# Cross-attention over 16 batches: gamma and variance loaded and turned by themselves, ahead of the context

## The diff under test

Gamma and variance get two loads of their own, which are the first on the two DMA-issuing engines, a tile of their own (in a region of `x_sb[1]` that is overwritten later) and a transpose of their own on TensorE. The chain for the scale reads them straight from PSUM and runs to its end before VectorE's first context transpose. The square root on ScalarE comes ahead of the context's conversion. The six other vectors are loaded behind both halves of the context; their transpose comes behind the fifth chunk's first products, and VectorE copies them out behind the last context transpose. The parts of the first context are dealt out to the two issuing engines in another way.

```diff
+        norm_rows = x_sb[1][0:2 * KC, 3, 0:P]
-        VECTORS = (w_b, bn_gamma, bn_beta, bn_mean, bn_var, theta_b, phi_b, g_b)
+        VECTORS = (w_b, bn_beta, bn_mean, theta_b, phi_b, g_b)
...
# SyncE
-            load_first_ctx(sp, (0, 2), 0)
-            load_vectors(sp, range(0, 4))
-            load_first_ctx(sp, (0, 2), 1)
+            sp.dma_start(norm_rows[KC:2 * KC, :], bn_var.rearrange("(m p) -> m p", p=P)).then_inc(in_norm, 16)
+            load_first_ctx(sp, (0, 1), 0)
+            load_first_ctx(sp, (0, 1), 1)
+            load_vectors(sp, range(0, 3))
...
# ScalarE
-            load_first_ctx(act, (1, 3), 0)
-            load_vectors(act, range(4, 8))
-            load_first_ctx(act, (1, 3), 1)
+            act.dma_start(norm_rows[0:KC, :], bn_gamma.rearrange("(m p) -> m p", p=P)).then_inc(in_norm, 16)
+            load_first_ctx(act, (2, 3), 0)
             act.wait_ge(ident_done, 2)
             nc.scalar.activation(tmp[:, 7, :], ident[:, 0:KC], ACT.Sqrt)
+            load_first_ctx(act, (2, 3), 1)
+            act.wait_ge(vec_step, 1)
+            nc.scalar.activation(tmp[:, 1, :], tmp[:, 0, :], ACT.Sqrt).then_inc(root_done, 1)
+            load_vectors(act, range(3, 6))
             hi(ident_r[:, :], ident[:, :], ident_r_made)
             for c in range(CH):
                 ctx_hi(0, c)
-                if c == 3:
-                    act.wait_ge(vec_step, 2)
-                    nc.scalar.activation(tmp[:, 1, :], tmp[:, 0, :], ACT.Sqrt).then_inc(root_done, 1)
...
             act.wait_ge(ones_done, 1)
+            act.wait_ge(vec_taken, 1)
...
# VectorE
+            gamma_, var_ = NORM_BANK[:, 0:KC], NORM_BANK[:, KC:2 * KC]
-            dve.wait_ge(in_first[0], 16 * QT)
-            for c in range(RING):
-                transpose_chunk(0, c)
-            dve.wait_ge(vec_turned, 1)
-            chain(nc.vector.tensor_copy(vec_cols[:, :], wbank[3][:, 0:5 * KC + 3 * KI]))
+            dve.wait_ge(norm_turned, 1)
             chain(nc.vector.tensor_scalar(ve, var_, EPS, None, ALU.add))
-            dve.wait_ge(in_first[1], 16 * QT)
-            transpose_chunk(0, 4)
             dve.wait_ge(root_done, 1)
             chain(nc.vector.reciprocal(r0, root))
-            transpose_chunk(0, 5)
             chain(nc.vector.tensor_tensor(r2, r0, r0, ALU.mult))
-            transpose_chunk(0, 6)
             chain(nc.vector.tensor_tensor(r3, r2, ve, ALU.mult))
-            transpose_chunk(0, 7)
             chain(nc.vector.tensor_scalar(r4, r3, -0.5, 1.5, ALU.mult, ALU.add))
             chain(nc.vector.tensor_tensor(r2, r0, r4, ALU.mult))
             chain(nc.vector.tensor_tensor(r0, r2, gamma_, ALU.mult))
             nc.vector.tensor_scalar(scale[:, :], r0, 1.0 / N, None, ALU.mult).then_inc(scale_made, 1)
+            for h in range(2):
+                dve.wait_ge(in_first[h], 16 * QT)
+                for c in range(RING):
+                    transpose_chunk(0, h * RING + c)
+            dve.wait_ge(vec_turned, 1)
+            nc.vector.tensor_copy(vec_cols[:, :], VEC_BANK[:, 0:3 * KC + 3 * KI]).then_inc(vec_taken, 1)
...
# TensorE
+            def turn_norm():
+                pe.wait_ge(ident_done, 2)
+                pe.wait_ge(in_norm, 16 * 2)
+                nc.tensor.transpose(NORM_BANK[:, 0:2 * KC], norm_rows, ident[0:2 * KC, 0:2 * KC]).then_inc(norm_turned, 1)
             def turn_vectors():
-                pe.wait_ge(ident_done, 2)
-                pe.wait_ge(in_vec, 16 * 8)
+                pe.wait_ge(in_vec, 16 * len(VECTORS))
+                pe.wait_ge(vec_step, 7)
...
+            turn_norm()
             pe.wait_ge(ident_r_made, 1)
...
                     for c in range(CH):
                         s_chunk(c)
-                        if c == 1:
+                        if c == RING:
                             turn_vectors()
```

More of the change, by code:

```diff
@@ L108, in xattn_kernel @@
         p1 = sb("p1", [P, KI])
-        vec_rows = sb("vec_rows", [5 * KC + 3 * KI, P])
-        vec_cols = sb("vec_cols", [P, 5 * KC + 3 * KI])
-        bt_col, bp_col, bg_col = (vec_cols[:, 5 * KC + i * KI:5 * KC + (i + 1) * KI] for i in range(3))
+        vec_rows = sb("vec_rows", [3 * KC + 3 * KI, P])
+        vec_cols = sb("vec_cols", [P, 3 * KC + 3 * KI])
+        bt_col, bp_col, bg_col = (vec_cols[:, 3 * KC + i * KI:3 * KC + (i + 1) * KI] for i in range(3))
         nbp_col = sb("nbp_col", [P, KI])
@@ L157, in xattn_kernel @@
         W_BANK = [wbank[3], wbank[4]]
+        NORM_BANK = VEC_BANK = wbank[3]
         TP_BANK = [wbank[1], wbank[2], wbank[0], wbank[3]]
@@ L173, in xattn_kernel @@
         vec_step = sem("vec_step")
-        vec_turned = sem("vec_turned")
+        vec_turned, vec_taken = sem("vec_turned"), sem("vec_taken")
+        in_norm, norm_turned = sem("in_norm"), sem("norm_turned")
         root_done, scale_made = sem("root_done"), sem("scale_made")
@@ L487, in transpose_chunk @@
                                     ctx_sb[:, :, 32 * c:32 * c + 32]).then_inc(ctxT_made, 1)
-            wb_, gamma_, beta_, mean_, var_ = (vec_cols[:, i * KC:(i + 1) * KC] for i in range(5))
+            wb_, beta_, mean_ = (vec_cols[:, i * KC:(i + 1) * KC] for i in range(3))
+            gamma_, var_ = NORM_BANK[:, 0:KC], NORM_BANK[:, KC:2 * KC]
             ve, root, r0, r2, r3, r4, wm = (tmp[:, i, :] for i in range(7))
-            dve.wait_ge(in_first[0], 16 * QT)
-            for c in range(RING):
-                transpose_chunk(0, c)
-            dve.wait_ge(vec_turned, 1)
-            chain(nc.vector.tensor_copy(vec_cols[:, :], wbank[3][:, 0:5 * KC + 3 * KI]))
+            dve.wait_ge(norm_turned, 1)
             chain(nc.vector.tensor_scalar(ve, var_, EPS, None, ALU.add))
-            dve.wait_ge(in_first[1], 16 * QT)
-            transpose_chunk(0, 4)
             dve.wait_ge(root_done, 1)
             chain(nc.vector.reciprocal(r0, root))
-            transpose_chunk(0, 5)
             chain(nc.vector.tensor_tensor(r2, r0, r0, ALU.mult))
-            transpose_chunk(0, 6)
             chain(nc.vector.tensor_tensor(r3, r2, ve, ALU.mult))
-            transpose_chunk(0, 7)
             chain(nc.vector.tensor_scalar(r4, r3, -0.5, 1.5, ALU.mult, ALU.add))
@@ L628, in body @@
                 if first(b):
+                    dve.wait_ge(vec_taken, 1)
                     chain(nc.vector.tensor_tensor(wm, wb_, mean_, ALU.subtract))
@@ L667, in mm @@
                 return nc.tensor.matmul(dst, lhsT, rhs, start=start, stop=stop, skip_group_check=True)
+            def turn_norm():
+                pe.wait_ge(ident_done, 2)
+                pe.wait_ge(in_norm, 16 * 2)
+                nc.tensor.transpose(NORM_BANK[:, 0:2 * KC], norm_rows, ident[0:2 * KC, 0:2 * KC]).then_inc(norm_turned, 1)
             def turn_vectors():
-                pe.wait_ge(ident_done, 2)
-                pe.wait_ge(in_vec, 16 * 8)
-                rows = 5 * KC + 3 * KI
-                nc.tensor.transpose(wbank[3][:, 0:rows], vec_rows[:, :], ident[0:rows, 0:rows]).then_inc(vec_turned, 1)
+                pe.wait_ge(in_vec, 16 * len(VECTORS))
+                pe.wait_ge(vec_step, 7)
+                rows = 3 * KC + 3 * KI
+                nc.tensor.transpose(VEC_BANK[:, 0:rows], vec_rows[:, :], ident[0:rows, 0:rows]).then_inc(vec_turned, 1)
             def turn_theta_phi():
@@ L693, in turn_w @@
                     if k == 0:
-                        pe.wait_ge(vec_step, 1)
+                        pe.wait_ge(vec_taken, 1)
                     else:
```

## What the kernel has to compute

```python
g_x = conv1x1(g_w, g_b, x_2).transpose(0, 2, 1)
theta_x = conv1x1(theta_w, theta_b, x).transpose(0, 2, 1)
phi_x = conv1x1(phi_w, phi_b, x_2)
W = einsum('bnc,bcm->bnm', theta_x, phi_x) / phi_x.shape[-1]
y = einsum('bnm,bmc->bnc', W, g_x).transpose(0, 2, 1)
wy = conv1x1(w_w, w_b, y)
inv_std = rsqrt(bn_var + 1e-5)
wy = bn_gamma * (wy - bn_mean) * inv_std + bn_beta
return wy + x
```

## Where the time went without the edit

| | |
|---|---|
| median of 3 runs | 796.55 us (795.48 to 796.59) |
| the profiled execution | 797.28 us, span 795.5 us |
| TensorE matmul busy | 778.5 us, 98% |
| VectorE, ScalarE, GpSimd busy | 524.7, 305.4 and 540.8 us |
| the chain that ended last | PE 96%, DVE 2%, ACT 1%, DMA 1% |

### One profiled run, no edit

One profiled execution on the slowest core, in us unless ns is written; L12 is line 12 of the kernel. 1 busy time (PEld: TensorE's weight loads), 2 busy tenths in 40 slices (PEclk: granted clock), 3 DMA queues, 4 the chain that ended last, 5 costly groups with the idle time before them and its releaser, 6 DMA issues.

```text
span 795.5 us, 11592 instructions
## 1 busy us (share of the span) xinstructions
PE 778.5 (98%) x4045; PEld 665.4 (84%) x4045; DVE 524.7 (66%) x889; ACT 305.4 (38%) x514; POOL 540.8 (68%) x358
## 2 busy tenths in 40 slices
PE   4999999999999999999999999999999999999997
PEld 4688888888888888888888888888888888888886
DVE  3787584857758497584857758497584857758254
ACT  3734442325334143442325334143442325334131
POOL 4969785777857579585777857579585777857500
PEclk9999999999999999999999999999999999999999
DMA  9828255171643707255171633707255171630202
GB/s 235 195 107 211 107 117 201 33 219 67 167 150 73 243 0 211 105 115 201 31 220 65 167 149 73 243 0 211 105 117 200 29 223 64 168 150 1 106 1 105
DMA packets 55127, 103.17 MB, mean 130 GB/s; under 512 B 2474, under 2 KB 37956, under 8 KB 55108
## 3 DMA queue, kind: packets, MB, share of 16 engines
q1 hardware_dynamic: 52976, 101.86, 43.7%
q10 hardware_dynamic: 2132, 1.05, 0.8%
HBM read 69.35 MB, written 33.55 MB: 129 GB/s over the span
## 4 chain that ended last, share of the span: by engine, by line
PE 96%; DVE 2%; ACT 1%; DMA 1%; issue 0%; DVEq 0%; SPq 0%; ACTq 0%
PE wbank L667 56%; PE gbank L667 36%; PE wbank L830 1%; DMA ctx_sb<-in_ctx_dram 1%; PE wbank L708 1%; PE wbank L686 0%; ACT ctxT_hi L340 0%; DVE x_sb L486 0%; PE wbank L714 0%; ACT x_sb L366 0%; DVE ctxT L486 0%; DVE th_lo L583 0%; DVE tmp L509 0%; DVE tmp L508 0%; ACT x_hi L340 0%
## 5 line engine op out<-in xcount | busy, mean ns | idle before, releaser
L286 POOL TENSOR_TENSOR ctxT_lo<-ctxT,ctxT_hi 128x512 fp32r<-128x512 f32 x124 | 167.6, 1353 | 200.1 <-ACT ctxT_hi L340 200.1
L297 POOL TENSOR_TENSOR ctx_sum<-ctx_sum,ctxT 128x512 f32<-128x512 f32 x108 | 163.7, 1516 | 0.2
L315 POOL TENSOR_TENSOR x_lo<-x_sb,x_hi 128x1024 fp32r<-128x1024 f32 x60 | 142.4, 2406 | 0.0
L340 ACT ACTIVATE mt<-wbank 128x512 fp32r<-128x512 f32 x64 | 37.9, 597 | 242.7 <-PE wbank L667 242.7
L657 DVE SCALAR_TENSOR_TENSOR x_sb<-wbank,const,x_sb 128x512 f32<-128x512 f32 x112 | 79.2, 747 | 67.6 <-PE wbank L667 67.6
L667 PE MATMUL wbank<-ctxT_lo,ctxT_hi 128*128 128x512 f32 x512 | 121.0, 392 | 0.0
L518 DVE TENSOR_TENSOR stage<-gbank,mt 128x384 f32<-128x384 f32 x64 | 28.3, 485 | 139.8 <-PE gbank L667 139.7
L667 PEld LDWEIGHTS wbank<-ctxT_lo,ctxT_hi 128*128 128x128 f32 x512 | 95.1, 189 | 18.6 <-POOL ctxT_lo L286 0.2
L340 ACT ACTIVATE ctxT_hi<-ctxT 128x512 fp32r<-128x512 f32 x124 | 76.5, 628 | 87.9 <-DVE ctxT L486 87.9
L667 PE MATMUL gbank<-ctxT_hi 128*128 128x384 f32 (+1 forms) x512 | 80.5, 313 | 10.2 <-ACT ctxT_hi L340 10.2
L667 PEld LDWEIGHTS gbank<-ctxT_hi 128*128 128x128 f32 x512 | 79.8, 191 | 12.0 <-issue 10.2
(11 more groups left out here) (107 smaller groups left out, 1363.3 us busy)
## 6 DMA issues: line engine op xcount, KB each, us to landing
x_sb<-in_x_dram SPq DMA_DIRECT2D x16, 2048.0 KB, 7.8
out_dram<-x_sb SPq DMA_DIRECT2D x64, 512.0 KB, 2.6
ctx_sb<-in_ctx_dram SPq DMA_DIRECT2D x60, 512.0 KB, 8.5
ctx_sb<-in_ctx_dram ACTq DMA_DIRECT2D x4, 256.0 KB, 7.4
ctx_sb<-in_ctx_dram SPq DMA_DIRECT2D x4, 256.0 KB, 7.3
x_sb<-in_L_xattn_w_w_dram SPq DMA_DIRECT2D x1, 512.0 KB, 11.8
stage<-in_L_xattn_theta_w_dram SPq DMA_DIRECT2D x1, 512.0 KB, 12.7
phi_nat<-in_L_xattn_phi_w_dram SPq DMA_DIRECT2D x1, 512.0 KB, 12.8
```

The lines of the kernel that those rows point to most:

```text
L286: nc.gpsimd.tensor_tensor(ctxT_lo[:, c, :], turned_ctx(b, c), f(ctxT_hi[:, c, :]), ALU.subtract).then_inc(sem_, 1)
L297: nc.gpsimd.tensor_tensor(ctx_sum[:, :], ctx_sum[:, :], src, ALU.add).then_inc(ctxT_used, 1)
L315: nc.gpsimd.tensor_tensor(x_lo[:, k, :], x_sb[par][:, k, :], f(x_hi[:, k, :]), ALU.subtract).then_inc(x_lo_made, 1)
L340: nc.scalar.activation(dst, src, ACT.Copy).then_inc(sem_, 1)
```

## Measured

The edit hardly moved the run time (-0.26%).

The changed kernel takes 793.76 us (median of 9 runs, 793.54 to 793.98) against 795.62 us (795.13 to 796.88, 9 runs) in the same comparison: ratio 0.9974, 95% interval 0.9966 to 0.9983. The profiled execution took 793.55 us, with a span of 791.8 us.

What follows compares the result with a forecast made beforehand. Behind batch 0 the kernel was taken as bound by TensorE, so its set-up stall reaches the end. An earlier restart, 0.5 us, plus about 0.5 us of clock gave 1.0 us less: 795.5 us, range 793.9 to 796.9.

Steps and rivals of the forecast that it cites:

- The gain is carried to the end, as TensorE bounds all behind batch 0.: Behind batch 0 TensorE bounds the kernel, so a set-up stall of TensorE, here 1.91 us, is carried to the end.
- ScalarE is late because of the scale.: Before TensorE's restart at 27.04: ScalarE comes late to mt, having waited 2.94 us for the scale, then scaled W.
- The context and all behind it come about 0.3 us later.: At the first loads: the two loads put in front delay the context and everything behind it by some 0.3 us.
- x lands at 23.7 us and leaves a stall of 0.9 us.: x, issued at 6.84, lands at 23.7; x_hi starts near 24.0, not 24.5; TensorE's stall shrinks from 1.9 to about 0.9 us.
- Half of the clock's loss is spared, 0.5 us.: Behind TensorE's stall the granted clock averaged 0.63 over four microseconds, worth up to 1.5 us; about 0.5 us is gained.
- The rival, a scale chain held up by late small loads,: Small loads land late, the chain holds VectorE beyond 10.5, time 797.8 us; slower by over 0.2% had chance 0.07.

## Looking back

### Why the prediction was wrong, and what it had right

The forecast was 795.5 us, 1.0 us below the 796.55 us first measured for the kernel before, in a range of 793.9 to 796.9; the measured time is 793.76 us, 1.86 us below 795.62 us (ratio 0.9974, 0.9966 to 0.9983). So the forecast lay 1.7 us too high. Some 0.9 of that is its starting point, a median of three executions where nine gave 795.62, and 0.8 is a gain forecast too small. The main cause of the outcome is a pair of equal size. The new deal of the first context brings the transfers forward, and the early scale takes away TensorE's stall ahead of its second group of W transposes. With the computing as before and only the new loads, the kernel took 794.57 us; with the new computing and the loads as before, 794.57 us as well; each is 1.05 us below 795.62. Within the loads' share it is the deal that counts: with only the deal put back, the changed kernel took 794.76 us, 1.0 us more.

- **"The gain is carried to the end, as TensorE bounds all behind batch 0."** Right behind batch 0: from TensorE's last `t_block` group to the end of the span every trace has 742.7 to 743.3 us. Wrong within batch 0, where the prediction looked no further than the stall. VectorE's last two parts of `gram_lo` came to lie almost wholly beside GpSimd's `x_lo` and took 4.08 us, against 2.02 and 3.40 in two traces of the kernel before. The step behind them, `low_lo`, then started 1.53 us behind ScalarE's `low_hi`, against 0.53 and 0.83. With one of the two parts moved into idle time that distance was 0.53 us, and the changed kernel took 792.90 us, 0.9 us less. Measured against the second trace of the kernel before, some 0.7 us was given back by the change (1.53 less 0.83); the rest was lost before as well.
- **"ScalarE is late because of the scale."** Right. The chain ended at 5.32 us, before the context came, and with only the loads new, ScalarE still waited 2.95 us for the scale and TensorE 1.70 us for `mt`.
- **"The context and all behind it come about 0.3 us later."** Wrong, and the step that cost most. The sum put the change of the deal at nothing, without a reason. SyncE now loads parts 0 and 1 of the context and ScalarE parts 2 and 3, where they had 0 and 2, and 1 and 3. Each part goes to 32 partitions of its own, so the parts that both queues move first were in partitions 0 to 31 and 32 to 63, and are now in 0 to 31 and 64 to 95. With only that altered in the kernel before, the DMA rate from 4 to 8 us went from 213 to 246 GB/s and the first context transpose from 8.59 to 7.46 us. In time, the old deal put back into the changed kernel cost 1.0 us; the new deal alone brought the kernel before 0.7 us, which is not certain by itself (ratio 0.9992, 0.9982 to 1.0002). The two loads in front cost something only with the new deal: in the changed kernel that transpose starts at 8.00 us, and at 7.31 with the new order and no loads in front. With the old deal and order it starts at 8.41 us behind the two loads, and at 8.68 and 8.59 without them.
- **"x lands at 23.7 us and leaves a stall of 0.9 us."** Wrong. In the changed kernel `x_hi` starts at 21.51 us and no stall is left. Even with the old loads it started at 22.69, and `mt` waited for TensorE's first phase. So 23.7, read from a single trace of the kernel before, was too late even without the deal, by 1 us: with the old loads x was issued at 6.35 us and landed 16.3 us later, while in the trace that the prediction used it was issued at 6.84 and took 16.9. A second trace of the kernel before has 6.67 and 16.6. Why x was sooner in the changed kernel with the old loads stays open.
- **"Half of the clock's loss is spared, 0.5 us."** Not borne out as a term of the median. A second trace of the kernel before had the stall, of 1.10 us, with a granted clock of 1.00 behind it, and a span of 794.0 in place of 795.5 us. The trace that the prediction rested on is of an execution of 797.28 us, against a median of 795.62. The loss is real but comes in about a quarter of the executions: in the kernels that keep the stall, the granted clock averaged over the span was 0.998 in 18 of 75, and in the kernel before such executions took some 0.9 us more than the others. In the kernels without the stall it was so in none of 34. So the loss was not halved but is not seen at all any more, and the median had held almost none of it.
- **The rival, a scale chain held up by late small loads,** did not come: VectorE's first step on the variance started at 2.69 us and its last ended at 5.32.

On the deal, the Trainium skill, page "SBUF — State Buffer", section "Door 1: The DMA port swizzle", states that partitions 32 apart share a DMA port of SBUF and that partitions 64 apart lie on different ones. The trace agrees in direction: parts 32 partitions apart, moved at the same time, went at 213 GB/s, and parts 64 apart at 246, which is 15% more and far from twice as much. The page gives some 218 GB/s as the most that partitions 0 to 63 reach by themselves, and the old deal's 211 to 220 GB/s over four traces lie near it. That the ports are the reason is argued from the rule, and what holds the new deal at 235 to 248 was not tried; shown is only that the deal does it.

On the give-back: a `gram_lo` part of 128x384 took 0.55 us at its fastest, and the two parts, of 128x384 and 128x512, took 4.08 us together beside GpSimd. The same page, in the section "SBUF: two separate sides", has a VectorE instruction with two SBUF inputs and a GpSimd instruction that reads SBUF take turns at a shared pair of ports: the one that starts first keeps the pair for its whole instruction. The trace agrees in kind: the longer of the two took 2.88 us, and one of GpSimd's parts of `x_lo` takes about 2.4. That this is the reason for the 4.08 us is argued; shown is what moving one part away brought.

### What to carry to other kernels

When a loading step is dealt out to two queues, look at which partitions both queues fill at the same moment, and treat a change of the deal as a change of the rate; measure it by the GB/s of that window. When a stall is taken away early in the kernel, follow each engine's list to the next point where they meet, since an engine bound by its own work, here GpSimd with `x_lo`, does not move forward with the rest and its neighbour runs into it. Take more than one trace before a clock or a landing time becomes a term of a sum of 1 us, and more than three executions before their median becomes its starting point.

### What was not expected of the hardware

- With the same bytes and packets in the whole program (103.17 MB, 55127) and a DMA share of 1.22 to 1.23, the transfers of 4 to 8 us moved at 246 GB/s or at 213, by the deal alone.
- TensorE's first four matmuls took 1.40 us in the changed kernel, and a like group later 0.75 us, while the granted clock of that window reads 1.00. How long the slow phase lasts differs between executions of one kernel: the second such group took 0.99 us in one trace of the kernel before and 1.27 us in the other, and the first phase ended 0.9 us apart.
- A stall of 1.91 us was followed by a granted clock of 0.50 from 28 to 30 us; behind stalls of 1.82 us (the new deal alone), 1.70 us (the new loads) and 1.10 us (the kernel before again) it stayed at 1.00. These are single traces: each of these three kernels also had 2 or 3 of 10 executions with an average clock of 0.998.
